# One product of 256 columns for both tiles of a unit in the second pass of a graph convolution, with the tiles loaded as quarters of a pair

## The diff under test

Both tiles of a unit come into one buffer, as four quarters of the pair, and each of the 49 products takes 256 columns, 128 of either tile. The product of the pair stands at the head of the iteration, where the even tile stood; the one after the logits is gone. The copy of the sums, the fold, the scaling and the relu are done once for a unit, 256 columns wide. The partial sums have one buffer of 256 columns where there were two of 128. The rest of the kernel is unchanged.

```diff
-            pz = zone.tile("partial_sums", [P, 2, P])
+            pz = zone.tile("partial_sums", [P, UT])
+            Apair = Region(at_t, at_t_end).tile("adjacency_pair", [P, 2, NB, P])
...
+            quarters = [(k * NB // 16 * 4, (k + 1) * NB // 16 * 4 if k < 3 else NB) for k in range(4)]
+            s_ld = [msem(f"adjacency_in{a}") for a in range(4)]
...
-            summed = bank[0][:, 0:P]
+            summed = bank[0][:, 0:UT]
...
-                def adjacency(t):
-                    for a, (p, q) in enumerate(((0, HB2), (HB2, NB))):
-                        if t >= 2:
-                            sp.wait_ge(s_sp, 2 * (t - 2) + a + 1)
-                        sp.dma_start(A[t % 2][:, p:q, :], adj_dram[t].rearrange("p (h d) -> p h d", d=P)[:, p:q, :]).then_inc(s_ld[t % 2][a], 16)
+                def adjacency(v):
+                    for a, (p, q) in enumerate(quarters):
+                        if v >= 1:
+                            sp.wait_ge(s_sp, 4 * (v - 1) + a + 1)
+                        for j, t in enumerate(tiles(v)):
+                            sp.dma_start(Apair[:, j, p:q, :], adj_dram[t].rearrange("p (h d) -> p h d", d=P)[:, p:q, :]).then_inc(s_ld[a], 16)
...
-                def multiply(t):
+                def multiply(v):
-                    if t >= 1:
-                        pe.wait_ge(s_pz, t)
-                    o = summed
-                    for a, (p, q) in enumerate(((0, HB2), (HB2, NB))):
-                        pe.wait_ge(s_ld[t % 2][a], 16 * (t // 2 + 1))
+                    if v >= 1:
+                        pe.wait_ge(s_pz, v)
+                    o, m = summed, len(tiles(v))
+                    for a, (p, q) in enumerate(quarters):
+                        pe.wait_ge(s_ld[a], 16 * (tiles(v)[-1] + 1))
                         for hb in range(p, q):
-                            last = pe.matmul(o[L * (hb % 4):L * (hb % 4) + L, :], g2[:, hb, :], A[t % 2][:, hb, :], start=(hb < 4), stop=True,
+                            last = pe.matmul(o[L * (hb % 4):L * (hb % 4) + L, 0:wide(v)], g2[:, hb, :], Apair[:, 0:m, hb, :], start=(hb < 4), stop=True,
                                              skip_group_check=True)
-                        if a == 0:
+                        if a < 3:
                             last.then_inc(s_sp, 1)
...
                 for n in range(NU + 3):
                     v1, v2, v3 = n - 1, n - 2, n - 3
-                    if live(v1) and 2 * n - 1 < NB:
-                        fold_sums(2 * n - 1)
                     if live(n):
-                        multiply(2 * n)
+                        multiply(n)
...
                     if live(n):
-                        fold_sums(2 * n)
+                        fold_sums(n)
...
-                    if live(n) and 2 * n + 1 < NB:
-                        multiply(2 * n + 1)
                     if live(v2):
                         pe.wait_ge(s_both, v2 + 1)
```

More of the change, by code:

```diff
@@ L994, in gnn_moe_kernel @@
             zidx = zone.tile("tail_slots", [P, 2, NE], u32)
-            s_ld = [[msem(f"adjacency_in{b}{a}") for a in range(2)] for b in range(2)]
+            quarters = [(k * NB // 16 * 4, (k + 1) * NB // 16 * 4 if k < 3 else NB) for k in range(4)]
+            s_ld = [msem(f"adjacency_in{a}") for a in range(4)]
             s_x = [msem(f"x_in{k}") for k in range(XRING)]
@@ L1009, in gnn_moe_kernel @@
             block = c.enter_context(nc.Block())
-            HB2 = NB // 2
             def tiles(v):
@@ L1019, in live, with group @@
                 return 0 <= v < NU
-            def group(t):
-                g = t // 2 % 4
+            def group(v):
+                g = v % 4
                 return slice(L * g, L * g + L)
-            def place_of(t):
-                return slice(P * (t % 2), P * (t % 2) + P)
-            summed = bank[0][:, 0:P]
+            summed = bank[0][:, 0:UT]
             folded = bank[1][:, 0:UT]
@@ L1056, in _ @@
                 sp.dma_start(raws[0][1][:, :, :], w2s.rearrange("(k p) d -> p k d", p=P)).then_inc(s_raw, 16)
-                adjacency(1)
                 rows_in(0)
@@ L1061, in _ @@
                 for n in range(NU + 3):
-                    if 2 * n + 2 < NB:
-                        adjacency(2 * n + 2)
                     if n + 1 < NU:
+                        adjacency(n + 1)
                         rows_in(n + 1)
@@ L1067, in _ @@
                         sums_out(n - 3)
-                    if 2 * n + 3 < NB:
-                        adjacency(2 * n + 3)
                     if n == 3:
@@ L1087, in multiply @@
                         for hb in range(p, q):
-                            last = pe.matmul(o[L * (hb % 4):L * (hb % 4) + L, :], g2[:, hb, :], A[t % 2][:, hb, :], start=(hb < 4), stop=True,
+                            last = pe.matmul(o[L * (hb % 4):L * (hb % 4) + L, 0:wide(v)], g2[:, hb, :], Apair[:, 0:m, hb, :], start=(hb < 4), stop=True,
                                              skip_group_check=True)
-                        if a == 0:
+                        if a < 3:
                             last.then_inc(s_sp, 1)
-                    if t == 0:
+                    if v == 0:
@@ L1093, in multiply @@
                         half_sums(pe, m2, bank[7])
                         pe.wait_ge(m2.s_used, m2.tiles(pe) + 1)
-                    for h in range(2):
-                        last = pe.matmul(o[0:L, h * P2:(h + 1) * P2], ident[:, h * H:h * H + L], GT[:, t, :],
-                                         start=False, stop=True, skip_group_check=True)
+                    for j, t in enumerate(tiles(v)):
+                        for h in range(2):
+                            last = pe.matmul(o[0:L, j * P + h * P2:j * P + (h + 1) * P2], ident[:, h * H:h * H + L], GT[:, t, :],
+                                             start=False, stop=True, skip_group_check=True)
@@ L1098, in multiply, with fold_sums @@
                     last.then_inc(s_sp, 1)
[L1100 to L1106, removed]
+                def fold_sums(v):
+                    pe.wait_ge(s_pz, v + 1)
+                    if v >= 1:
+                        pe.wait_ge(s_zs, v)
+                        pe.wait_ge(s_dr, v)
+                    pe.matmul(folded[group(v), 0:wide(v)], fold[:, :], pz[:, 0:wide(v)], start=True, stop=True, skip_group_check=True).then_inc(s_z, 1)
@@ L1113, in _ @@
                     v1, v2, v3 = n - 1, n - 2, n - 3
-                    if live(v1) and 2 * n - 1 < NB:
-                        fold_sums(2 * n - 1)
                     if live(n):
-                        multiply(2 * n)
+                        multiply(n)
                     if live(v1):
-                        pe.wait_ge(s_zr, tiles(v1)[-1] + 1)
-                        g = group(2 * v1)
+                        pe.wait_ge(s_zr, v1 + 1)
+                        g = group(v1)
                         pe.matmul(bank[1][0:H, 0:wide(v1)], wd1t[g, :], zT[g, 0:wide(v1)], start=True, stop=True).then_inc(s_d, 1)
@@ L1173, in _, with partials, relu @@
                 act.dma_start(disQ[0:L, fours, 0:P], dis_dram[NB - 1:NB, :].broadcast_to([L, P])).then_inc(s_dq, 16)
[L1175 to L1185, removed]
+                def partials(v):
+                    act.wait_ge(s_sp, 4 * v + 4)
+                    if v >= 1:
+                        act.wait_ge(s_z, v)
+                    act.activation(pz[:, 0:wide(v)], summed[:, 0:wide(v)], ACT.Copy).then_inc(s_pz, 1)
+                def relu(v):
+                    act.wait_ge(s_zs, v + 1)
+                    if v >= 4:
+                        act.wait_ge(s_d, v - 3)
+                    act.activation(zT[group(v), 0:wide(v)], z0[group(v), 0:wide(v)], ACT.Relu, bias=b2c[group(v), :]).then_inc(s_zr, 1)
                 for n in range(NU + 3):
                     v1, v2 = n - 1, n - 2
-                    if live(v1) and 2 * n - 1 < NB:
-                        relu(2 * n - 1)
                     if live(n):
-                        partials(2 * n)
+                        partials(n)
                     if live(v1):
@@ L1205, in _ @@
                     if live(n):
-                        relu(2 * n)
+                        relu(n)
                     if live(v1):
@@ L1216, in _ @@
                         act.activation(rows[:, v2 % RRING, 0:w, WGAP:WGAP + 1], dl[:, 0:w].unsqueeze(2), ACT.Tanh, scale=0.5).then_inc(s_tw, 1)
-                    if live(n) and 2 * n + 1 < NB:
-                        partials(2 * n + 1)
                     if n == 0:
@@ L1258, in _, with scale @@
                 link(v.tensor_scalar(b2s_t[:, :], b2s_t[:, :], 0.5, None, ALU.add))
-                def scale(t):
-                    v.wait_ge(s_z, t + 1)
-                    if t == 0:
+                def scale(u):
+                    w = wide(u)
+                    v.wait_ge(s_z, u + 1)
+                    if u == 0:
                         v.wait_ge(s_dq, 80)
-                    if t >= 8:
```

(9 more changed lines are left out.)

## What the kernel has to compute

```python
h = relu(gcn_conv(x, src, dst, ew, W1, b1))        # 6250 x 64
z = relu(gcn_conv(h, src, dst, ew, W2, b2))        # 6250 x 32, the pass that is changed
d = relu(z @ Wd1 + bd1)
x_hat = sigmoid(d @ Wd2 + bd2)                     # 6250 x 256
x = x + x_hat                                      # input was layernorm(x)
# then, with n = layernorm(x): x + shared(n) + routed(n)
shared = gelu(n @ W1s + b1s) @ W2s + b2s
rw = softmax(n @ Wr); topw, topi = top_k(rw, 2)    # 8 experts
```

## Where the time went without the edit

| | us |
|---|---|
| median of 3 runs | 2304.59 |
| lowest and highest | 2299.53, 2305.27 |
| the profiled execution's own time | 2302.7 |
| its span in the profile | 2301.0 |
| TensorE busy, whole span | 1972.5 (86%) |
| VectorE busy, whole span | 1390.3 (60%) |
| ScalarE busy, whole span | 1027.3 (45%) |
| TensorE busy from 1200 to 1360 us | 154.46 of 160 |
| VectorE busy from 1200 to 1360 us | 75.89 of 160 |
| share of the DMA engines, 1200 to 1360 us | 0.89, at 332 GB/s |
| L1088, product of the second pass | 156.7 busy |

### Profiler output for the unedited kernel

How to read it: one execution, slowest core, us unless ns; L and a number is a source line. 1 busy time by engine, 2 the same in 40 slices (tenths; PEclk the granted TensorE clock), 3 DMA queues, 4 the chain that set the end, 5 groups by cost and what they waited for, 6 DMA issues and landing times. The chain is left out here.

```text
span 2301.0 us, 59490 instructions
## 1 busy us (share of the span) xinstructions
PE 1972.5 (86%) x25363; PEld 1877.2 (82%) x25363; DVE 1390.3 (60%) x2666; ACT 1027.3 (45%) x1908; POOL 391.5 (17%) x325
## 2 busy tenths in 40 slices
PE   0555179999999999759999999996999999999994
PEld 0444079999999999648999999986999999999994
DVE  7533299999999999524444444444444444445442
ACT  2432045555555555314343434343555555555552
POOL 1400210000000000002121212122423232232221
PEclk9995589999999999879999999997999999999997
DMA  7200435555555555699988888831423342332224
GB/s 223 66 0 1 141 140 248 233 226 240 251 242 226 232 247 248 229 369 400 378 329 328 330 327 331 327 145 46 101 44 80 74 87 44 82 78 46 42 46 134
DMA packets 108539, 423.58 MB, mean 184 GB/s; under 512 B 23482, under 2 KB 80330, under 8 KB 89294
## 3 DMA queue, kind: packets, MB, share of 16 engines
q1 hardware_dynamic: 74465, 365.61, 41.1%
q0 software_dynamic: 26432, 47.57, 9.5%
q10 hardware_dynamic: 7436, 7.37, 1.0%
HBM read 222.52 MB, written 204.38 MB: 186 GB/s over the span
## 5 line engine op out<-in xcount | busy, mean ns | idle before, releaser
L753 ACT ACTIVATE adj<-psum,evict_scale 128x784 f32<-128x784 f32 x392 | 337.4, 911 | 371.2 <-PE psum L792 370.7
L792 PE MATMUL psum<-key_weight,eq_low 128*128 128x98 f16 x6272 | 341.5, 212 | 30.4 <-DVE key_weight L685 30.4
L792 PEld LDWEIGHTS psum<-key_weight,eq_low 128*128 128x128 f16 x6272 | 314.7, 98 | 59.6 <-issue 42.6
L685 DVE TENSOR_TENSOR key_weight<-eq_high,weights 128x3136 f16<-128x3136 f16 x196 | 356.0, 1816 | 0.0
L915 PE MATMUL psum<-w_parts,h_parts_routed 128*128 128x256 f32 x2544 | 322.4, 287 | 15.9 <-DVE h_parts_routed L933 15.9
L915 PEld LDWEIGHTS psum<-w_parts,h_parts_routed 128*128 128x128 f32 x2544 | 312.6, 194 | 17.3 <-DVE h_parts_routed L933 17.3
L904 PE MATMUL psum<-x_parts_routed,w_parts 128*128 128x256 f32 x2544 | 316.7, 284 | 2.8 <-DVE x_parts_routed L1560 2.8
L904 PEld LDWEIGHTS psum<-x_parts_routed,w_parts 128*128 128x128 f32 x2544 | 311.6, 193 | 3.4 <-DVE x_parts_routed L1560 3.4
L804 PE MATMUL psum<-adj,g 128*64 128x128 f32 x4802 | 312.0, 275 | 0.4 <-ACT adj L753 0.4
L804 PEld LDWEIGHTS psum<-adj,g 128*64 128x64 f32 x4802 | 276.9, 137 | 6.8 <-ACT adj L753 0.6
L933 DVE TENSOR_TENSOR h_parts_routed<-gelu_out_routed,h_parts_routed 128x512 fp32r<-128x512 f32 x212 | 146.3, 692 | 218.9 <-ACT h_parts_routed L927 218.8
(11 more groups left out here) (278 smaller groups left out, 1996.0 us busy)
## 6 DMA issues: line engine op xcount, KB each, us to landing
adjacency<-adj SPq DMA_DIRECT2D x49, 3136.0 KB, 10.7
adj<-adjacency SPq DMA_DIRECT2D x49, 1600.0 KB, 10.3
adj<-adjacency SPq DMA_DIRECT2D x49, 1536.0 KB, 7.2
xin<-expert_rows SPq DMA_DIRECT2D x54, 260.0 KB
x_first<-in_x_dram ACTq DMA_DIRECT2D x4, 1536.0 KB, 20.6
x<-in_x_dram SPq DMA_DIRECT2D x24, 256.0 KB, 10.7
result_sums<-x SPq DMA_DIRECT2D x24, 256.0 KB, 3.2
raw_up<-in_L_ffn_W1p_dram POOLq DMA_DIRECT2D x6, 1024.0 KB, 5.4
```

The source lines that it names most:

```text
L685: v.tensor_tensor(KW[b][:, :, :, :, :], eqhi[b][:, :, :, :].unsqueeze(1).broadcast_to([P, 4, g8, NB, 2]), w, ALU.mult).then_inc(s_key, 1)
L753: act.activation(o, sums_of.rearrange("p b (k h) -> p h b k", h=NB), ACT.Copy, scale=evs[:, :]).then_inc(s_ev, 1)
L792: last = pe.matmul(o, eqlo[b][:, q, :, r], KW[b][:, 2 * w:2 * w + 2, q, :, r], start=(w == 0), stop=(w == 1))
```

## Timing with the edit

Run time went up by 5.1%.

| | before | changed |
|---|---|---|
| median of 5 runs, us | 2304.59 | 2422.49 |
| lowest and highest, us | 2299.53, 2305.87 | 2417.72, 2429.31 |
| ratio to before, 95% interval | | 1.0514, 1.0496 to 1.0532 |
| the profiled execution's own time, us | 2302.7 | 2417.72 |
| span in the profile, us | 2301.0 | 2416.0 |

The kernel is 5.1% slower. The profiled execution of the changed kernel was the fastest of its five, so its span differs from the one before by 115.0 us where the medians differ by 117.9 us.

The account below looks back on a forecast made before the run. TensorE, busy almost without a break, was taken to set a steady unit's end. Gap and head at 3.1 us plus clock at 2.9 us, 6.0 us over some 21 units, gave 126 us; forecast 2425 us, range 2368 to 2440 us.

Parts of the forecast that it names:

- The wide product is worth 0.3 us a unit: Product passes: a pair of tiles at 256 columns needs about 5.7 us instead of 6.0, 7 us in all.
- The odd tile leaves a gap that VectorE's chain keeps open, and the head grows: 3.1 us a unit: Between logits and choices TensorE has nothing for about 4.0 us; the head grows by 2.8 plus 0.3 us a unit.
- The prediction's own case of a clock that holds in every gap: TensorE stays at 2.4 GHz in every gap: the sum would be 65 us, the kernel 2370 us.
- The gap lowers the clock: 2.9 us a unit: L904 after the gap runs at 1.2 GHz, as in the drain (8.56 us instead of 6.01): 2.9 us a unit.
- The start may give back a few us: At the start, where loads set the pace, the finer quarters may give back a few us.
- Loads only get easier: Loads need 6.3 MB a unit, and a longer unit only eases them.
- The sum: 126 us for 21 units: Units 3 to 23, some 21 units, each 6.0 us longer: 126 us.
- The strongest way to the other side: VectorE's chain ends early enough to hide the gap: gain about 14 us, 2291 us; faster by over 0.3% had 0.04.

## Review

### Why the prediction was right, and which of its terms were off

The main cause of the measured 117.9 us is the place of the product, not its width and not its loads. The product of the odd tile stood between the router's logits and the product of the choices, where TensorE must wait for VectorE. With both tiles multiplied at the head of the unit the wait there grew from 0.79 to 3.97 us, and in each such gap TensorE's clock fell to 1.2 GHz (granted clock 0.50). A unit of two tiles became 5.40 us longer, from 22.77 to 28.17 us: 3.15 us for the uncovered work and 2.25 us for the clock. Three runs show it. The kernel before with only that move, narrow products and old loads kept, took 2426.23 us. The changed kernel with half of its wide product moved back took 2297.09 us. The changed kernel with the gap filled by useless products kept the clock at 2.4 GHz and took 2372.69 us.

The prediction said 2425 us, 2368 to 2440 us, and slower with a chance of 0.93; 2422.49 us was measured. Its mechanism held, but the price of the clock was 13.7 us too high in all, the start went the other way by 7.5 us, and 5.9 us less were spent in a part that the change hardly touches. These partly offset each other: that the forecast came within 3 us of the measurement is in part luck.

- **The wide product is worth 0.3 us a unit.** The 98 passes took 5.80 us against about 6.0 us for two tiles, 0.2 to 0.25 us. In the unit's time even that does not show: with old loads and narrow products at the head a unit took 28.03 us, with the wide one 28.17 us. Half the passes is not half the time: a pass of 256 columns takes 59.2 ns (5.80 us over 98), one of 128 columns 30.8 ns (3.02 us over 98).
- **The odd tile leaves a gap that VectorE's chain keeps open, and the head grows: 3.1 us a unit.** Measured 3.15 us: the unit of 28.17 us less the 2.25 us that filling the gap gave back, less the 22.77 us of before. The prediction's own case of a clock that holds in every gap was 2370 us; with the gap filled it was 2372.69 us.
- **The gap lowers the clock: 2.9 us a unit.** This is the step that was sized wrong. It measured 2.25 us, and 13.7 us less over 21 units. The prediction took one gap of the drain, after which the 48 products of L904 took 8.56 us. In the changed kernel those of units 3 to 23 took 7.23 to 8.65 us, 7.84 us on average, against 6.01 us at the high clock. In the drain the clock fell 0.1 us before the gap ended, and nearly all of the 6.8 us that it stayed low were busy time. In 16 of the 21 gaps of the changed kernel it fell 0.5 to 3.15 us before the end and stayed low for 6.8 us as well: the earlier it fell, the more of that was idle and cost nothing, and L904 took from 8.39 down to 7.23 us. In the other five it fell earliest, 3.35 to 3.41 us before the end, but stayed low for 10.2 us, and L904 took 8.6 us again. (Times of fall and lengths are worked out from the granted clock in windows of 0.25 us.) The drain's case was near the dear end of these.
- **The start may give back a few us.** It went the other way. Unit 3 starts 7.5 us later than before, in a pass that began 0.7 us earlier. The kernel with old loads and narrow products at the head starts unit 3 even later, 11.6 us after the kernel before, and the one with the new loads and half of the product moved back 6.3 us before it. So this too is the place. In unit 2 the changed kernel waited 7.07 us for the quarters of the pair (1.69, 3.79 and 1.59 us), the kernel before 1.03 us for a half; and the product, now at the head, no longer covers VectorE's chain, for which TensorE waited 4.82 us there instead of 0.16 us. That the wait for the quarters comes from needing the whole pair at once while the loads still set the pace is a reading of these waits that no run tested, nor does one tell how much of the 7.5 us each wait is worth. With all of the product at the head, the pair and its quarters start unit 3 at 1054.02 us and the old tiles and halves at 1058.16 us; that may be the few us that were hoped for, but width differs there too.
- **Loads only get easier.** So it was in units 3 to 23, where the DMA engines' share fell from 0.89 to 0.69 and TensorE waited for no load in either kernel; at the start it was not so, as said above.
- **The sum: 126 us for 21 units.** Measured in the profiled pair: 113.4 us in those units, 7.5 us up to the head of unit 3, and 5.9 us less after the head of unit 24, together the 115.0 us between the spans. The 5.9 us lie in the drain and in the routed experts, which the change leaves alone but for the single tile of unit 24; no run tells what makes them. That stretch took 776.3 us in the kernel before, 770.4 us in the changed one and 775.3 to 783.6 us in the three others.
- **The strongest way to the other side**, that VectorE's chain ends early enough to hide the gap, did not come about: from the start of the tanh to the product of the choices it took 4.72 us before and 4.73 us in the changed kernel.

The clock: the windows of one microsecond around a gap show 1.00 up to where it falls and 0.50 behind that, and values between only where the clock changes. The Trainium skill, "TensorE: Matmul & The Clock Gate", section "HAM oscillation — how this bites in real kernels", describes a kernel that waits between its bursts of products and starts each burst at the low clock again. The trace agrees: all 21 gaps of 3.96 to 3.98 us in units 3 to 23 were followed by a slow L904, and with the 3.70 us of filling in place none was seen in the steady units. The same page, section "What's actually happening", gives two levels of this clock, half and full rate, and the rows bear that out with 0.50 and 1.00.

### What to carry to other kernels

In an interleaved pipeline a piece of work is worth more than its own duration where it covers another engine's chain. Before merging two pieces into one wider operation, ask which of the two places can be given up; the merged operation can still be cut in halves that stand in both, which here took 2297.09 us, 7.8 us less than the kernel before; how much of that is the width the runs do not tell. Look for a place in the same trace where the covered work is already missing, as in a drain: it shows the wait that will appear, and that TensorE's clock will fall. What the lower clock costs it shows for one gap only: there 2.9 us were read off, and the mean of 21 gaps was 2.25 us.

### What the runs showed of the hardware

TensorE with more to do was faster: 16 passes of useless work in each unit (3.70 us) took 49.8 us off the kernel. A gap of 3.97 us cost 1.2 to 2.6 us in the products of L904 behind it, depending on where in the gap the clock fell and on how long it stayed low: 6.8 us, idle time included, in 16 of 21 gaps, and 10.2 us in the five where it fell earliest. The dear and the cheap gaps came in a regular turn: L904 took 8.61, 7.91, 7.50 and 7.27 us in four successive units and then 8.63 us again.
